# Attention with a feed-forward gate on eight cores: side units from the third chunk on, projections as units, another order of waits in the opening

### Which function is being tuned?

```python
xn = _layernorm(x)                                   # x: 2 x 2048 x 256
q  = einsum('bse,oe->bso', xn, wq) + bq              # keys and values are q too
qh = q.reshape(16, 2, 2048, 16)                      # plain reshape: a head is 256 tokens of one batch, 16 places each
s  = softmax(qh @ qh.T / 16) @ qh -> reshape -> @ wu + bu
h  = _layernorm(xn) * gamma + beta
z  = silu(h @ dequant(fc1_q) + b1) @ dequant(fc2_q) + b2   # 256 -> 1024 -> 256
out = x + s * silu(xn + 0.5 * z)
```

### Which lines change?

Side units (41 now) go into one place per chunk, from chunk 3 of the first group on (chunks 0 to 2 have none), and from the third chunk of each later group on. The output projection of a finished group takes such a place itself, in the sixth chunk. The last side unit, a check of the operands' range, moves behind the last chunk. In the opening, DVE takes ten more steps of `rest` before it waits for the first projection, saves the first group's values earlier, and PE makes the head's top before the second four keys; ten idle transposes go. Scores wait for the four keys that they read rather than for all sixteen, and the ring is waited for by halves. POOL rounds the first weights later. The diff, cut:

```diff
-WARM = (34, 6, 6, 10, 18)
+WARM = (34, 6, 6, 18)
-RING = 3
+REST_STEPS = 10
+RING = 6
+SCORE_SLOTS = 3
...
 TURN_X, PROJECT_Q, ROWS_Q, TURN_H, TOP, FC1, FC2 = 0, 2, 4, 6, 8, 9, 9 + EH * FC
-CHECK = FC2 + EH * FC
-SIDE_SLOTS = [t for t in range(CHUNKS) if t < CH or t % CH >= 5][:CHECK + 1]
+SIDE = FC2 + EH * FC
+PROJECT_FROM = 4
+FIRST_SIDE = 2
...
+def side_order():
+
+    places, unit, projected = {}, 0, 0
+    for i, (halves, before, chunks, behind) in enumerate(STEPS):
+        for behind_chunks, wanted, weighed in ((False, before, chunks.start), (True, behind, chunks.stop)):
+            g, c = divmod(weighed - 1, CH)
+            if not wanted or weighed <= FIRST_SIDE or weighed - 1 >= CHUNKS - 1 or (c < 1 and g) or c > CH - 2:
+                continue
+            if projected < g and c >= PROJECT_FROM:
+                places[i, behind_chunks] = ("project", projected), weighed - 1, halves.stop - 1
+                projected += 1
+            elif unit < SIDE:
+                places[i, behind_chunks] = unit, weighed - 1, halves.stop - 1
+                unit += 1
+    assert unit == SIDE and projected == GROUPS - 1
+    return places
...
-            round_weights(0)
...
             for g in range(1, GROUPS):
                 square(g)
+            round_weights(0)
...
+            for n in range(HALVES):
+                exponential(0, n)
                 for f in range(FC):
-                    if t == SIDE_SLOTS[FC1 + EH * f + 1] + 1:
+                    if n == SCORED_AT[FC1 + EH * f + 1]:
                         tanh(0, f)
                 for h in range(EH):
-                    if t == SIDE_SLOTS[FC2 + FC * (h + 1) - 1] + 2:
+                    if n == SCORED_AT[FC2 + FC * (h + 1) - 1] + 2:
                         exp_u(0, h)
             act.wait_ge(wide_ready, 1)
...
-            for _ in range(2 * LATER):
+            for _ in range(2 * LATER + REST_STEPS):
                 next(rest)
             dve.wait_ge(q0_in_psum, 1)
             by_place = q0_ps.rearrange("p (h d c) -> p c h d", h=EH, d=HD)
             dve.tensor_copy(q0_hi[:, :, :].rearrange("p (c h) d -> p c h d", h=EH), by_place).then_inc(q0_hi_ready, 1)
+            save_values(0, q0_ps).then_inc(values_ready, 1)
...
-            save_values(0, q0_ps).then_inc(values_ready, 1)
...
+            def normalise(again, g):
                 n = group_count(again, g)
...
+            def save_s(again, g):
+                n = group_count(again, g)
...
+            for i, (_, _, chunks, _) in enumerate(STEPS):
+                side_at(i, False)
+                for t in chunks:
+                    g, c = divmod(t, CH)
+                    if c == CH - 1 and g < GROUPS - 1:
+                        normalise(0, g)
+                        if g == 0:
+                            seed_u(0)
+                        if g < 2:
+                            excesses(g)
+                    for q in range(GROUPS):
...
+                            gate_reciprocal(0, 1, q)
+                side_at(i, True)
+            normalise(0, GROUPS - 1)
+            dve.wait_ge(check_in_psum, 1)
+            dve.tensor_reduce(excess_all[:, :], acc_ps[0][0:1, 0:P], AX.X, ALU.max).then_inc(excess_ready, 1)
+            dve.wait_ge(excess_ready, 7)
+            dve.tensor_scalar(wide[:, :], excess_all[:, :], 1.0, None, ALU.is_gt).then_inc(wide_ready, 1)
+            save_s(0, GROUPS - 1)
...
             turn_queries0(0)
             turn_queries0(1)
+            pe.wait_ge(own_diag_ready, 1)
+            head_tops(0, 1, top0_ps).then_inc(tops_in_psum, 1)
             turn_keys0(1)
-            pe.wait_ge(own_diag_ready, 1)
-            pe.wait_ge(values_ready, 1)
-            head_tops(0, 1, top0_ps).then_inc(tops_in_psum, 1)
-            keep_warm(PA, WARM[3])
...
-                    pe.wait_ge(side_free, done - 1)
+                if not again and HEAD_OF_SIDE[n]:
+                    g = HEAD_OF_SIDE[n]
+                    if HEAD_OF_SIDE[n - 1] < g:
+                        pe.wait_ge(acc_turned, EH * g)
+                    if n == SIDES_BEFORE_PROJECT[g - 1]:
+                        pe.wait_ge(s_saved, EH * g)
+
+                def side_is_free():
+                    if n:
+                        pe.wait_ge(side_free, done - 1)
+
...
+                        pe.wait_ge(keys0_ready, 4)
                     pe.wait_ge(xn_ready[1], LATER)
-                    if n == 0:
-                        pe.wait_ge(keys0_ready, 2)
+                    side_is_free()
                     for i in range(LATER):
-                        mm = pe.transpose(bank[:, i * P:(i + 1) * P], xn[:, 1 + i, h * P:(h + 1) * P], ident[:, :])
+                        mm = pe.transpose(place[:, i * P:(i + 1) * P], xn[:, 1 + i, h * P:(h + 1) * P], ident[:, :])
                 elif n < ROWS_Q:
                     h = n - PROJECT_Q
...
+            def score_half(again, n):
+                t, h = divmod(n, 2)
                 g, c = divmod(t, CH)
-                if not again and g and c == 0:
+                if not again and g == 0:
+                    if c % 4 == 0 and h == 0:
+                        pe.wait_ge(keys0_ready, c // 4 + 1)
+                    if t == 0:
+                        pe.wait_ge(queries0_ready, h + 1)
+                    if n == 1:
+                        pe.wait_ge(head_top_ready, 1)
+                elif not again and c == 0 and h == 0:
                     pe.wait_ge(stacked[g], 16 * STACKS)
-                if not again and not g and c < 4:
-                    if c == 0:
-                        pe.wait_ge(queries0_ready, 1)
-                        pe.wait_ge(keys0_ready, 1)
-                    else:
-                        pe.wait_ge(keys0_ready, 4)
-                for h in range(2):
-                    half = again * 2 * CHUNKS + 2 * t + h
-                    if not again and t == 0 and h == 1:
-                        pe.wait_ge(queries0_ready, 2)
-                        pe.wait_ge(head_top_ready, 1)
-                    if half >= 3:
-                        pe.wait_ge(exped, half - 2)
-
-                    score(score_ps[(2 * t + h) % 3], scored, t, h, again)
+                if n >= SCORE_SLOTS:
+                    pe.wait_ge(exped, again * HALVES + n - SCORE_SLOTS + 1)
+                score(score_ps[n % SCORE_SLOTS], t, h, again).then_inc(scored, 1)
...
+                    if not again:
+                        pe.wait_ge(side_free, SIDES_BEFORE_PROJECT[g])
                     pe.wait_ge(attn_T_ready, EH * (n + 1))
...
+            def side_at(again, i, behind):
+                if (i, behind) in SIDE_PLACES:
+                    what = SIDE_PLACES[i, behind][0]
+                    if what not in range(SIDE):
+                        project(again, what[1])
+                    elif not again:
+                        side(again, what)
+
             def attention(again):
-                scores(again, 0)
+                for i, (halves, _, chunks, _) in enumerate(STEPS):
+                    for n in halves:
+                        score_half(again, n)
+                        if n == 1 and not again:
+                            turn_keys0(2)
+                            pe.wait_ge(keys0_ready, 2)
+                            turn_keys0(3)
+                    side_at(again, i, False)
+                    for t in chunks:
+                        weigh(again, t)
+                    side_at(again, i, True)
                 if not again:
-                    turn_keys0(2)
-                    turn_keys0(3)
-                for t in range(CHUNKS):
-                    if t + 1 < CHUNKS:
-                        scores(again, t + 1)
-                    if not again and t in SIDE_SLOTS:
-                        if t > CH and t % CH == 5:
-                            pe.wait_ge(s_saved, EH * (t // CH))
-                        side(again, SIDE_SLOTS.index(t))
-                    weigh(again, t)
-                    if t % CH == 3 and t >= CH:
-                        project(again, t // CH - 1)
-                keep_warm(PC, WARM[4])
+                    pe.wait_ge(side_free, SIDE)
+                    pe.wait_ge(s_saved, EH * (GROUPS - 1))
+                    pe.wait_ge(excess_ready, 6)
+                    pe.transpose(acc_ps[0][0:1, 0:P], excess_top[:, :], ident[:, :]).then_inc(check_in_psum, 1)
+                keep_warm(score_ps[2], WARM[3])
                 project(again, GROUPS - 1)
```

More of the change, by code:

```diff
@@ L36, with pe_order @@
 LATER = GROUPS - 1
-WARM = (34, 6, 6, 10, 18)
+WARM = (34, 6, 6, 18)
 HIDDEN_STEPS = 6
-RING = 3
+REST_STEPS = 10
+RING = 6
+SCORE_SLOTS = 3
 CHUNKS = GROUPS * CH
+HALVES = 2 * CHUNKS
 NEWTON = 3
 TURN_X, PROJECT_Q, ROWS_Q, TURN_H, TOP, FC1, FC2 = 0, 2, 4, 6, 8, 9, 9 + EH * FC
-CHECK = FC2 + EH * FC
-SIDE_SLOTS = [t for t in range(CHUNKS) if t < CH or t % CH >= 5][:CHECK + 1]
+SIDE = FC2 + EH * FC
+PROJECT_FROM = 4
+FIRST_SIDE = 2
+def pe_order():
+    steps = [(range(0, 2), False, range(0), False)]
```

(182 more changed lines are left out.)

48 lines of the change are left out of this document (25 added, 23 removed).

### Where does the old version spend its time?

The page is one execution under the profiler, slowest core; times in us unless marked ns, Lnnn a source line. Parts: engine busy times, 40 slices in busy tenths (PEclk is TensorE's granted clock), DMA queues, the critical chain, the costliest instruction groups (busy, mean ns, idle before and its releaser), DMA issues.

```text
span 182.0 us, 3299 instructions; the slowest of 8 cores (180.1 to 182.0 us)
## 1 busy us (share of the span) xinstructions
PE 159.2 (87%) x1003; PEld 62.4 (34%) x1003; DVE 85.5 (47%) x201; ACT 141.8 (78%) x145; POOL 39.6 (22%) x52
## 2 busy tenths in 40 slices
PE   5967369998899998999999989999999799988770
PEld 5856113332233322433333324333333243222160
DVE  2647764587633470384444634533558033370060
ACT  3033805777879999899999998999999989999700
POOL 4033000352640440024333310000100000058300
PEclk9999956999999999999999999999999999999998
DMA  5895000049999999940000000000000000000201
GB/s 101 209 308 200 0 0 0 0 72 109 120 117 110 128 116 110 128 42 2 0 0 4 0 2 2 4 0 0 0 4 0 0 0 4 0 0 29 61 9 36
DMA packets 9592, 9.21 MB, mean 51 GB/s; under 512 B 1121, under 2 KB 8802, under 8 KB 9314
## 3 DMA queue, kind: packets, MB, share of 16 engines
q1 hardware_dynamic: 9570, 8.94, 34.5%
HBM read 3.70 MB, written 0.52 MB: 23 GB/s over the span
## 4 chain that ended last, share of the span: by engine, by line
PE 67%; issue 9%; ACT 9%; DVE 9%; POOL 1%; DVEq 0%; ACTq 0%; POOLq 0%
PE pair L1033 26%; PE pair L990 17%; ACT ring L481 9%; PE pair L979 6%; PE pair L878 6%; PE pair L970 5%; PE pair L1047 2%; PE pair L949 2%; DVE ln_tmp L538 2%; DVE own_diag L569 1%; DVE ln_rstd L543 1%; PE pair L944 1%; DVE length L560 1%; DVE values L554 1%; PE pair L893 1%
## 5 line engine op out<-in xcount | busy, mean ns | idle before, releaser
L481 ACT ACTIVATE ring<-pair,shift 128x1024 f32<-128x1024 f32 x128 | 133.4, 1128 | 19.4 <-PE pair L990 19.1
L1033 PE MATMUL pair<-ring,values 128*32 128x512 f32 x512 | 69.7, 616 | 5.9 <-ACT ring L481 5.9
L990 PE MATMUL pair<-queries,keys 64*128 64x512 f32 x256 | 47.6, 449 | 1.1 <-DVE keys L602 1.1
L990 PEld LDWEIGHTS pair<-queries,keys 64*128 64x128 f32 x256 | 19.9, 186 | 53.0 <-issue 52.7
L673 DVE SCALAR_TENSOR_TENSOR u<-pair,s_quarter,u 128x512 f32<-128x512 f32 x16 | 12.0, 752 | 20.2 <-PE pair L979 20.2
L1033 PEld LDWEIGHTS pair<-ring,values 128*32 128x32 f32 x512 | 10.6, 108 | 29.5 <-issue 29.4
L404 POOL TENSOR_SCALAR y_hi<-xn 128x512 fp32r<-128x512 f32 x8 | 4.9, 619 | 36.8 <-DVE xn L654 36.8
L878 PE MATMUL pair<-ident 128*128 128x128 f32 x74 | 11.3, 317 | 1.9 <-POOL ident L354 1.9
L411 POOL TENSOR_SCALAR q_sq<-q_sq 128x512 f32<-128x512 f32 x2 | 1.2, 617 | 53.7 <-ACT q_sq L471 53.7
L878 PEld LDWEIGHTS pair<-ident 128*128 128x128 f32 x74 | 10.4, 167 | 3.1 <-issue 3.0
L645 DVE SCALAR_TENSOR_TENSOR y_pre<-pair,cols,y_pre 128x512 f32<-128x512 f32 x8 | 6.0, 750 | 10.7 <-PE pair L970 10.7
(11 more groups left out here) (95 smaller groups left out, 120.3 us busy)
## 6 DMA issues: line engine op xcount, KB each, us to landing
w_int<-fc_q SPq DMA_DIRECT2D x2, 1024.0 KB, 10.4
keys<-q_hi SPq DMA_DIRECT2D x12, 128.0 KB, 6.6
keys<-q_lo SPq DMA_DIRECT2D x12, 128.0 KB, 7.8
queries<-q_hi SPq DMA_DIRECT2D x12, 64.0 KB, 6.4
queries<-q_lo SPq DMA_DIRECT2D x12, 64.0 KB, 7.9
x_in<-x_rows SPq DMA_DIRECT2D x4, 128.0 KB, 3.7
xT<-x_cols SPq DMA_DIRECT2D x1, 512.0 KB, 12.6
out_cols<-res SPq DMA_DIRECT2D x4, 128.0 KB, 1.9
```

What stands on the lines that cost most here:

```text
L481: act.activation(ring[:, t % RING, h * 2 * QT:(h + 1) * 2 * QT], score_ps[half % 3][:, :], ACT.Exp, bias=0.0 if again else shift[:, g:g + ...
L990: mm = pe.matmul(target[:, b * QT:(b + 1) * QT], keys[half, g, c, :], queries[half, g, 4 * h:4 * h + 4, :].rearrange("p c n -> p (c n)"), ...
L1033: mm = pe.matmul(acc_ps[g % 2][q * VW:(q + 1) * VW, :], values[:, g, c, :], ring[:, t % RING, q * QT:(q + 1) * QT], start=(c == 0), stop=( ...
```

### How long did it take before?

| | |
|---|---|
| time, median of 3 runs | 183.4 us (183.08 to 183.58) |
| profiled execution, own time | 183.6 us |
| its span on the slowest core (core 2) | 182.0 us; cores 180.1 to 182.0 |
| granted clock, mean of a core | 0.975 to 0.984 |
| PE busy | 159.2 us (87%), 1003 matmuls |
| ACT busy | 141.8 us (78%), of it 133.4 us in 128 exponentials |
| DVE busy / POOL busy | 85.5 us (47%) / 39.6 us (22%) |
| the chain that ended last | PE 67%, issue 9%, ACT 9%, DVE 9% |

### Faster or slower?

The edit saved 4.3% of the run time.

The changed kernel takes 175.51 us (median of 4 runs, 174.69 to 175.83) against 183.36 us before; the ratio is 0.957, with an interval of 0.953 to 0.960. The forecast was 176.6 us, in a range of 173.0 to 180.0.

The account below looks back on a forecast made before the run. Steady chunks were taken as bound by ACT and PE together, the opening by waits. 183.4 - 7.2 + 0.7 - 0.4 + 0.1 = 176.6 us, range 173.0 to 180.0.

Parts of the forecast that it names:

- The main cause: Opening: three chunks without a unit ahead of unit 0 let ACT run while DVE finishes the layer norm; -7.2 us.
- the chain of units: Units through DVE, 36 to 50 us: the chain is the same, so 2.8 us of ACT idling stay.
- long matmuls of a projection: 24 to 36 us: about 1 us of idling stays for the first of the two long projection units.
- The clock term: PE, 24 to 36 us: granted clock was 0.73; PE should stay busy and the clock not fall; no separate size.
- The ten layer norm steps: Ahead of the first projection: they take 2.4 us, DVE idles there only 1.66, so the start comes 0.7 us later.
- The start of the attention: Opening: ten transposes that go and the earlier first score give about 0.4 us back.
- The later chunks: Later chunks carry the same units in denser places; counted as nothing.
- The end: Check at the end adds 0.1 or 0.2 us; 0.1 in the sum.

### Why was the prediction right, and where its terms were not?

**The main cause, as forecast.** The kernel is 7.85 us faster mainly because the first three chunks carry no side unit. Before, PE stood for 3.75 us in front of the first unit, until DVE had finished the layer norm of the later groups at 24.2 us; ACT had run out of scores and idled 5.33 us, and PE's clock fell. With the units starting at chunk 3 in the kernel before, and nothing else changed, the time went from 183.32 to 178.07 us, 5.25 us and two thirds of the gain; with the units back at chunk 0 in the changed kernel, PE waited 2.55 us for the layer norm again and the time was 179.13 us. In the changed kernel the same unit comes at 26.07 us, 3.8 us after its data, and ACT runs 14 exponentials on end.

**Its size.** The forecast took 7.2 us out of the idle time between the first exponential and 50 us and left the chain of units as it is. The slowest cores of the profiled executions, cut at the first of the 128 exponentials, the 29th and the end of the last, show this (us):

| stretch | kernel before | with only the units' start moved | whole change |
|---|---|---|---|
| start to first exponential | 17.70 | 17.85 | 17.88 |
| first to 29th | 42.58 | 34.76 | 34.33 |
| 29th to the end of the last | 111.33 | 113.01 | 112.24 |
| from there to the end of the span | 10.4 | 10.6 | 9.8 |

The first 28 exponentials take 8.25 us less. About 1.0 of that is work that only moved: before, two of the gate's steps on ACT, which put off the next exponential by some 0.5 us each (59.76 to 60.28 us), lay ahead of the 29th, and now none does. That leaves 7.2 us by this estimate, as forecast. In the forecast's own windows of 17 to 50 us ACT's busy time rose by only 6.0 us (21.20 to 27.19), because windows of fixed time no longer hold the same chunks. The chain did stay: what is left up to 54 us are four waits of 0.93 to 1.43 us, two behind long matmuls of a projection (the forecast had put 1 us for one of them) and two behind waits for DVE, and a last one of 0.20.

**The clock term.** The forecast held that the clock would not fall again in 24 to 36 us. It went from 0.73 there to 1.00. TensorE has two levels here, 2.4 GHz (shown as 1.00) and 1.2 GHz (0.50, as over 24 to 30 us on the slowest core before), and a stretch that reads in between holds a piece of both. Before, PE was busy for 2.58 us of 17 to 24 us, and stood from 20.7 us to the end of them; with the three free chunks it is busy for 6.29. The Trainium skill, "TensorE: Matmul & The Clock Gate", section "What's actually happening", says that the clock follows how busy the engine was lately; these traces agree for this fall.

**The ten layer norm steps: charged, and not needed.** The forecast charged 0.7 us of start for the ten steps of the later groups' layer norm that DVE takes ahead of the first projection, since DVE idled for only 1.66 us where they take 2.4. On the slowest core the first token rows came later (the first turn's copy at 9.03 us instead of 8.37), the first projection with them, and DVE still idled 0.44 us behind the steps: no charge there. Cores whose rows came earlier did pay: on core 0 DVE took the projection's result 0.77 us after its end, behind the steps, and on core 6 after 0.11. So the charge was of the right size, but not on the core that sets the time. The steps bring nothing either. With the units at chunk 3, the kernel without them took 175.00 us, not distinguishable from 175.51. With the units at chunk 0 they were worth 3.1 us (182.23 to 179.13). They and the free chunks are two cures of one wait.

**The start of the attention: a gain missed, and lost again.** The forecast estimated 0.4 us from the shorter opening. The trace has more. Before, DVE's `own_diag`, which the head's top and with it the start hang on, ran beside POOL's rounding of the weights (core 2; the first two lines, DVE's key rows and POOL's squares, are needed further down):

```profile
11.87 0.68 DVE L594 CAST key_rows<-q_lo 128x1024 fp32r<-128x1024 f32 x1
...
12.11 0.92 POOL L363 TENSOR_TENSOR q_sq<-values 128x256 f32<-128x256 f32 x1 [0.23 <-DVE values L554]
...
13.37 1.90 POOL L369 TENSOR_SCALAR w_hi<-w_int 128x2048 fp32r<-128x2048 int32 x1 [0.35 <-DMA w_int<-fc_q]
...
13.93 1.43 DVE L569 TENSOR_SCALAR own_diag<-ident,own_top 128x128 f32<-128x128 f32 x1
```

`own_diag` took 1.43 us and ended at 15.36, 0.09 us behind POOL. On the eight cores it took 1.04 to 1.43 us and always ended 0.07 to 0.09 us behind POOL. In the changed kernel POOL rounds later, and the same operation takes 0.28 or 0.29 us. DVE's key rows got slower in exchange. They ran beside POOL's squares before as well, but then DVE began 0.24 us ahead, took 0.68 us, and POOL took 0.92. Now DVE saves the values one step earlier, POOL begins 0.03 us ahead and takes 0.61 us, and DVE takes 1.14:

```profile
12.50 0.61 POOL L402 TENSOR_TENSOR q_sq<-values 128x256 f32<-128x256 f32 x1
12.53 1.14 DVE L631 CAST key_rows<-q_lo 128x1024 fp32r<-128x1024 f32 x1
...
14.37 0.29 DVE L606 TENSOR_SCALAR own_diag<-ident,own_top 128x128 f32<-128x128 f32 x1
```

The Trainium skill, "SBUF — State Buffer", section "Who interferes with whom", says that VectorE and GpSimd share one pair of ports, that a VectorE operation in a mode that uses the pair contends for it with GpSimd, and that whoever issues first keeps it for the whole instruction while the other waits. The traces agree in this: the operation that began second is each time the one that took longer than elsewhere, and on every core `own_diag` ended right behind POOL's. No trace shows the mode, and no run changed only the order of the two engines, so the ports as the cause stay argued.

Cores that kept the full clock in the changed kernel do start at 15.8 and 16.1 us. On the other six PE stood for the key rows for 1.93 to 2.07 us, ran at 0.57 to 0.67 of its clock over 14 to 18 us, and started at 17.6 to 17.9 us, and the slowest core sets the time. Before the change this gap was 1.48 us on all eight cores, and the clock held; the 0.45 us more on the slowest core match the 0.46 that the key rows lost beside POOL. With twelve more idle transposes in that gap all cores kept the full clock, started at 15.8 to 16.2 us, and the time was 174.26 us. Before the change the cores had started at 16.7 to 17.8 us. So the opening's new order could have gained some 1.6 us of start on the latest core, and its own gap spent it.

**The later chunks: counted as nothing, and nearly nothing.** The forecast gave no gain to the denser units and the moved projections. From the 29th exponential to the end of the last the changed kernel takes 0.9 us more than the kernel before (112.24 and 111.33), which the two gate steps of ACT that moved there, about 1.0 us, account for. Inside it two things cancel. Units that begin three chunks later load the later chunks: with only their start moved the stretch takes 113.01 us. The denser places give 0.8 of that back. With the units at chunk 0 in the changed kernel the stretch is 111.35 us, as in the kernel before, so without the later start they give nothing.

**The end: put 0.1 us later, measured 0.6 earlier.** The forecast charged 0.1 us for the check that moved behind the last chunk. From the end of the last exponential to DVE's last operation it is 5.34 us before and after, so the check costs nothing there. The rest of the end, the last store and the closing of the program, got shorter: the whole end takes 9.9 to 10.7 us on the cores of the kernel before, and 8.8 to 9.8 on those of the changed one. No run shows why.

**Why the total came out well.** The main term was right in kind and size. The start was put 0.3 us later and measured 0.18 us later, but for another reason: a gain of the new order and the fall of the clock nearly cancelled, which is luck. The time lies 1.1 us below the forecast; 0.7 of it is the end of the span. The change beyond the units' start is worth 2.6 us (178.07 to 175.51), of which the profiled executions show 2.0: 0.4 up to the 29th exponential, where a wait of 0.74 us for all sixteen keys went away, 0.8 in the later chunks and 0.8 at the end. No run took these parts singly, so how the 2.6 us divide stays open.

### What carries over to other kernels?

Where a prologue's result is needed by work that is interleaved with a steady loop, try to start the interleaved work some iterations late before you speed up the prologue: here three unburdened chunks hid the layer norm, and ten steps moved ahead then bought nothing. Two cures of one wait do not add; price each with the other in place. Compare stretches by the same work and not by the same microseconds, when a change moves the work in time. After every reordering of an opening look at the clock of each core: a gap that the reordering leaves can spend what it gained, and only on some cores.

### What did the hardware show that was not expected?

One program, in one execution, went two ways. In the changed kernel PE's gap ahead of the key rows was 1.93 us on cores 2, 4 and 6, where the clock fell to 0.50, and 2.58 and 2.54 us on cores 0 and 5, where it stayed at 1.00. In the kernel with units from chunk 0 and without the ten steps it was 1.92 us on all eight cores, and the clock fell on two. So the length of the gap alone did not decide. Where the gap was 1.48 us (eight cores of the kernel before) or 0.62 to 1.58 us (eight cores with more transposes), the clock stayed. The six cores with the fallen clock started 1.5 to 2.1 us later than the other two.

A DVE operation of 0.29 us took 1.04 to 1.43 us beside a POOL operation of 1.90 us, on each core until just behind POOL's end. Of two operations that ran beside each other on these engines, the one that began 0.03 us later was the slow one: DVE's cast took 1.14 us behind POOL's squares, and 0.68 us when it began 0.24 us ahead of them.
